# Routing weights spread over the partitions by DMA and multiplied in by GpSimd

**Trace summary.** The page is one execution under the profiler, slowest core; times in us unless marked ns, Lnnn a source line. Parts: engine busy times, 40 slices in busy tenths (PEclk is TensorE's granted clock), DMA queues, the critical chain, the costliest instruction groups (busy, mean ns, idle before and its releaser), DMA issues. The chain is left out here.

```text
span 4353.2 us, 52924 instructions
## 1 busy us (share of the span) xinstructions
PE 3686.2 (85%) x12710; PEld 1304.4 (30%) x12710; DVE 3496.3 (80%) x5399; ACT 2353.1 (54%) x3591; POOL 2101.7 (48%) x1358
## 2 busy tenths in 40 slices
PE   3888878888788887888886699999999969999999
PEld 0222222222222222222222133333333324444444
DVE  2998999989999899998981588788888857667766
ACT  2665566755666556665662166666666623333333
POOL 2877788777887788877881122122222210000000
PEclk7898888988889888998898599899989879999999
DMA  3111111111111111111110211111111100000000
GB/s 116 56 48 64 64 56 43 49 62 65 55 42 51 61 65 54 42 53 59 65 54 32 81 58 42 49 59 44 46 59 54 41 23 6 5 5 5 5 8 8
DMA packets 104363, 201.81 MB, mean 46 GB/s; under 512 B 7406, under 2 KB 30846, under 8 KB 103710
## 3 DMA queue, kind: packets, MB, share of 16 engines
q1 hardware_dynamic: 104094, 199.47, 13.3%
HBM read 161.22 MB, written 37.29 MB: 46 GB/s over the span
## 5 line engine op out<-in xcount | busy, mean ns | idle before, releaser
L1009 POOL TENSOR_TENSOR state<-state,c_rep 128x1024 f32<-128x1024 f32 x512 | 1203.4, 2359 | 414.6 <-DVE state L854 388.2
L854 DVE TENSOR_TENSOR_SCAN state<-decay,p_drive 128x1024 f32<-128x1024 f32 x512 | 1170.7, 2287 | 57.2 <-DVE p_drive L846 17.2
L1692 DVE TENSOR_REDUCE row_max<-p_scores 128x1 f32<-128x512 f32 x1088 | 685.5, 679 | 160.2 <-PE p_scores L1438 158.4
L1586 ACT ACTIVATE probs_T<-p_scores_T 128x512 f32<-128x512 f32 x1024 | 563.6, 597 | 342.6 <-PE p_scores_T L1456 337.9
L687 ACT ACTIVATE decay<-dt_rep,a_neg 128x511 f32<-128x511 f32 x1030 | 672.6, 711 | 111.1 <-DVE state L854 102.9
L846 DVE TENSOR_TENSOR p_drive<-dtu_rep,p_b 128x1024 f32<-128x1024 f32 x512 | 627.0, 1225 | 91.4 <-DMA dtu_rep<-dt_scratch 29.3
L450 PE MATMUL p_y<-state,w 128*32 128x512 f32 x2064 | 618.3, 682 | 0.0
L439 PE MATMUL p_b<-b_parts,pick_b 128*128 128x512 bf16 x514 | 218.5, 426 | 341.0 <-DVE p_drive L846 339.8
L1438 PE MATMUL p_scores<-k_stack,q_stack 72*128 72x512 bf16 x1088 | 454.4, 430 | 31.2 <-DMA q_stack<-q_k_scratch 20.3
L1456 PE MATMUL p_scores_T<-q_stack,k_stack 75*128 75x512 bf16 x1024 | 413.1, 413 | 56.3 <-DMA q_stack<-minus_max_parts 44.7
L706 ACT ACTIVATE ffn_raw<-p_ffn,w 128x512 f32<-128x512 f32 x208 | 142.4, 685 | 500.5 <-PE p_ffn L510 250.5
(11 more groups left out here) (231 smaller groups left out, 4794.2 us busy)
## 6 DMA issues: line engine op xcount, KB each, us to landing
c_rep<-c_scratch SPq DMA_DIRECT2D x136, 256.0 KB
dt_rep<-dt_scratch SPq DMA_DIRECT2D x132, 256.0 KB
dtu_rep<-dt_scratch SPq DMA_DIRECT2D x132, 256.0 KB
k_stack<-q_k_scratch SPq DMA_DIRECT2D x216, 96.0 KB
q_stack<-q_k_scratch SPq DMA_DIRECT2D x216, 96.0 KB
dt_scratch<-dt_dtu SPq DMA_DIRECT2D x34, 512.0 KB, 5.4
q_k_scratch<-q_k_parts SPq DMA_DIRECT2D x36, 384.0 KB, 2.8
w<-w_in SPq DMA_DIRECT2D x1, 4456.0 KB, 14.4
```

The lines of the kernel that those rows point to most:

```text
L854: nc.vector.tensor_tensor_scan(flat(pair(hs, j)), flat(pair(dA, j)), flat(p_dr[:, :, :]), 0.0, ALU.mult, ALU.add).then_inc(scanned.sem, 1)
L1009: nc.gpsimd.tensor_tensor(pair(hs, j), pair(hs, j), crep[:, j % NG0, :].unsqueeze(1).broadcast_to([P, 2, T]), ALU.mult)\
L1586: nc.scalar.activation(pt[:, i % RP, :], p_st[i % 2][:, :], ACT.Exp).then_inc(exped.sem, 1)
L1692: nc.vector.tensor_reduce(mx[:, j, h:h + 1], p_s[i % 3][:, :], AX.X, ALU.max).then_inc(maxed.sem, 1)
```

**Timings so far.**

| | before |
|---|---|
| median of three runs | 4353.52 us (4337.27 to 4358.25) |
| profiled execution | 4354.97 us, span 4353.2 us |
| expert stage, 3700 to 3800 us: busy of 100 us | PE 100.00, DVE 69.31, ACT 31.95, POOL 5.07 |
| granted clock of PE there; DMA rate | 1.00 (2.4 GHz); 6 GB/s |
| one step: `exp_in` normalized at 3807.67 and again at 3857.32 us | 49.65 us |

**Reference program.**

```python
logits = tokens @ router_weight.T                 # 32 experts, H = 128, I = 64
scores = sigmoid(logits); sfc = scores + router_bias
# top 2 of 4 groups by the sum of each group's two best, then top 4 experts
topk_w = scores of the 4 chosen; topk_w = topk_w / (topk_w.sum(-1) + 1e-20) * 2.5
hidden = silu(tokens @ gate_w[e].T) * (tokens @ up_w[e].T)      # every expert e
mixed  = sum over the chosen e of topk_w[e] * (hidden @ down_w[e].T)
shared = the same form, one net of width 128, unweighted
return mixed + shared
```

**Modification.** The turned weights stay fp32 on 32 partitions (`route_w_T`), are stored to DRAM (64 KB), and come back by 16 DMAs per step, each with two experts' rows repeated 64 times over the 128 partitions (256 KB). The host orders the rows of gate, up and down so that the two experts of a pair take turns on the partitions. GpSimd multiplies the weights into the Silu output, before VectorE multiplies gate and up. The bf16 split is gone; gate, up, `gated` and `hidden` have three buffers each; `kth_best`, `choose` and `weights` run one iteration earlier, and the turn of the weights at iteration 9 instead of 12. GpSimd's two square-root pieces per step have places in its sequence.

```diff
-    hid = sb("hidden", [P, RHID, T])
+    wT = sb("route_w_T", [EX, 2, T])
+    w_rep = sb("route_rep", [P, 2, ET, T])
+
+
+
+    R = 3
+    HALF = ET // 2
+    sg = sb("gated", [P, R, T])
+    hid = sb("hidden", [P, R, T])
     dT = sb("mixed_T", [P, T])
     fo = sb("mixed", [P, TJ, D])
 
-    p_g = [pb(f"p_gate{k}", [P, T]) for k in range(2)]
-    p_u = [pb(f"p_up{k}", [P, T]) for k in range(2)]
-    p_w = [pb(f"p_route{k}", [P, T]) for k in range(2)]
+    p_g = [pb(f"p_gate{k}", [P, T]) for k in range(R)]
+    p_u = [pb(f"p_up{k}", [P, T]) for k in range(R)]
     p_d = pb("p_down", [P, T])
...
 
+    def before(signal, s, n):
+
+        return signal.at(s, n + 1 - R) if n >= R else signal.at(s - 1, min(MT, MT - R + 1 + (n + 1) % R))
+
     @block.sync
     def _(sp):
-        for s in range(NB):
+        prime(sp, "sync")
+
+        def save_weights(s, b):
+            sp.wait_ge(w_copied.sem, w_copied.at(s))
+            for k in range(2):
+                sp.wait_ge(w_here[k].sem, w_here[k].at(s - 2))
+            sp.dma_start(route_scratch[b], wT[:, b, :]).then_inc(w_saved.sem, 16)
+
+        def spread_weights(s, b, n):
+
+            if n == 0:
+                sp.wait_ge(w_saved.sem, w_saved.at(s))
+                sp.wait_ge(weighted.sem, weighted.at(s - 2))
+            rows = route_scratch[b, PAIR * n:PAIR * (n + 1), :].unsqueeze(0).broadcast_to([EH, PAIR, T])
+            sp.dma_start(w_rep[:, b, n, :], rows).then_inc(w_here[n // HALF].sem, 16)
+
+        def store(s):
             sp.wait_ge(added.sem, added.at(s))
             sp.dma_start(out[s].rearrange("(j p) d -> p j d", p=P),
                          xr[:, TJ * (s + FRONT):TJ * (s + FRONT + 1), :]).then_inc(stored, 16)
+
+        for s in range(NB):
+            save_weights(s, s % 2)
+            for n in range(ET):
+                spread_weights(s, s % 2, n)
+            if s >= 2:
+                store(s - 2)
+        for s in range(NB - 2, NB):
+            store(s)
+        for k in range(2):
+            sp.wait_ge(w_here[k].sem, w_here[k].at(NB - 1))
+        sp.wait_ge(w_saved.sem, w_saved.at(NB - 1))
         sp.wait_ge(stored, 16 * NB)
...
             for j in range(TJ):
-                last = nc.tensor.matmul(p_m[0:NTE, j * P:(j + 1) * P],
-                                        wp[:, j, :, :].rearrange("p k e -> p (k e)"), ident_b[:, :],
-                                        start=True, stop=True)
+                last = nc.tensor.transpose(p_m[0:EX, j * P:(j + 1) * P], wt[:, j, :], ident)
             last.then_inc(w_turned.sem, 1)
 
         def gate_up(s, b, n):
-            k = (n + b) % 2
-            pe.wait_ge(gated.sem, gated.at(s, n - 1))
-            nc.tensor.matmul(p_g[k][:, :], W("gate", MT, P)[:, n, :], xT[:, b, :], start=True, stop=True)\
+            pe.wait_ge(gated.sem, before(gated, s, n))
+            nc.tensor.matmul(p_g[n % R][:, :], W("gate", MT, P)[:, n, :], xT[:, b, :], start=True, stop=True)\
                 .then_inc(gate_ready.sem, 1)
-            pe.wait_ge(upped.sem, upped.at(s, n - 1))
-            nc.tensor.matmul(p_u[k][:, :], W("up", MT, P)[:, n, :], xT[:, b, :], start=True, stop=True)\
+            pe.wait_ge(upped.sem, before(upped, s, n))
+            nc.tensor.matmul(p_u[n % R][:, :], W("up", MT, P)[:, n, :], xT[:, b, :], start=True, stop=True)\
                 .then_inc(up_ready.sem, 1)
-
-        def spread_w(s, b, n):
-
-            if n == 0:
-                pe.wait_ge(w_copied.sem, w_copied.at(s))
-            pe.wait_ge(weighted.sem, weighted.at(s, n - 1))
-            nc.tensor.matmul(p_w[n % 2][:, :], pick[:, n, :], wT[:, b, :], start=True, stop=True)\
-                .then_inc(w_ready.sem, 1)
 
         def down(s, n):
             if n == 0:
                 pe.wait_ge(d_read.sem, d_read.at(s - 1))
-            if n < ET:
-                pe.wait_ge(weighted.sem, weighted.at(s, n + 1))
-            else:
-                pe.wait_ge(upped.sem, upped.at(s))
-            nc.tensor.matmul(p_d[:, :], W("down", MT, D)[:, n, :], hid[:, n % RHID, :],
+            pe.wait_ge(upped.sem, upped.at(s, n + 1))
+            nc.tensor.matmul(p_d[:, :], W("down", MT, D)[:, n, :], hid[:, n % R, :],
                              start=(n == 0), stop=(n == MT - 1)).then_inc(down_done.sem, 1)
...
-            if n == 12:
+            if n == 9:
...
         def w_copy(s, b):
             act.wait_ge(w_turned.sem, w_turned.at(s))
-            act.wait_ge(w_ready.sem, w_ready.at(s - 2))
-            nc.scalar.activation(wT[:, b, :], p_m[0:NTE, :], ACT.Copy).then_inc(w_copied.sem, 1)
-
-        def silu(s, b, n):
-            k = (n + b) % 2
+            act.wait_ge(w_saved.sem, w_saved.at(s - 2))
+            nc.scalar.activation(wT[:, b, :], p_m[0:EX, :], ACT.Copy).then_inc(w_copied.sem, 1)
+
+        def silu(s, n):
             act.wait_ge(gate_ready.sem, gate_ready.at(s, n + 1))
-            act.wait_ge(upped.sem, upped.at(s, n - 1))
-            nc.scalar.activation(sg[:, k, :], p_g[k][:, :], ACT.Silu).then_inc(gated.sem, 1)
+            act.wait_ge(upped.sem, before(upped, s, n))
+            nc.scalar.activation(sg[:, n % R, :], p_g[n % R][:, :], ACT.Silu).then_inc(gated.sem, 1)
...
             dve.wait_ge(routed.sem, routed.at(s, 17))
+            dve.wait_ge(w_turned.sem, w_turned.at(s - 1))
             nc.vector.tensor_tensor(wt[:, :, :], sc[:, :, :], over[:, :, :], ALU.mult).then_inc(routed.sem, 1)
...
-        def split(s):
-
-            for k in range(PARTS):
-                dve.wait_ge(split_done.sem, split_done.at(s, 2 * k))
-                if k == 0:
-                    dve.wait_ge(routed.sem, routed.at(s, 22))
-                    dve.wait_ge(w_turned.sem, w_turned.at(s - 1))
-                if k == PARTS - 1:
-                    nc.vector.tensor_copy(wp[:, :, k, :], wt[:, :, :]).then_inc(routed.sem, 1)
-                    continue
-                nc.vector.tensor_copy(wp[:, :, k, :], wt[:, :, :]).then_inc(split_done.sem, 1)
-                dve.wait_ge(split_done.sem, split_done.at(s, 2 * k + 1))
-                nc.vector.tensor_tensor(wt[:, :, :], wt[:, :, :], wp[:, :, k, :], ALU.subtract)\
-                    .then_inc(split_done.sem, 1)
-
-        def multiply_up(s, b, n):
-            k = (n + b) % 2
+        def multiply_up(s, n):
             dve.wait_ge(up_ready.sem, up_ready.at(s, n + 1))
-            dve.wait_ge(gated.sem, gated.at(s, n + 1))
-
-            dve.wait_ge(down_done.sem, down_done.at(s, n - 2) if n >= RHID else
-                        down_done.at(s - 1, MT - 1 if n == 0 else MT))
-            nc.vector.tensor_tensor(hid[:, n % RHID, :], p_u[k][:, :], sg[:, k, :], ALU.mult)\
+            if n < ET:
+                dve.wait_ge(weighted.sem, weighted.at(s, n + 1))
+            else:
+                dve.wait_ge(gated.sem, gated.at(s))
+
+            dve.wait_ge(down_done.sem, before(down_done, s, n))
+            nc.vector.tensor_tensor(hid[:, n % R, :], p_u[n % R][:, :], sg[:, n % R, :], ALU.mult)\
                 .then_inc(upped.sem, 1)
-
-        def weigh(s, n):
-            dve.wait_ge(upped.sem, upped.at(s, n + 1))
-            dve.wait_ge(w_ready.sem, w_ready.at(s, n + 1))
-            nc.vector.tensor_tensor(hid[:, n % RHID, :], hid[:, n % RHID, :], p_w[n % 2][:, :], ALU.mult)\
-                .then_inc(weighted.sem, 1)
...
                 group_ranks(s)
+            if n == 6:
+                kth_best(s)
             if n == 7:
-                kth_best(s)
+                choose(s)
             if n == 8:
-                choose(s)
-            if n == 9:
                 weights(s)
-            if n == 10:
-                split(s)
...
 
+        def weigh(s, b, n):
+            pool.wait_ge(gated.sem, gated.at(s, n + 1))
+            if n % HALF == 0:
+                pool.wait_ge(w_here[n // HALF].sem, w_here[n // HALF].at(s))
+            nc.gpsimd.tensor_tensor(sg[:, n % R, :], sg[:, n % R, :], w_rep[:, b, n, :], ALU.mult)\
+                .then_inc(weighted.sem, 1)
+
         rstd(0, 0, x_stats, x_rstd)
-        with pool.Fori(0, NB) as s:
-            rstd(s + 1, 0, x_stats, x_rstd)
-            rstd(s - 1, 1, fo_stats, fo_rstd)
+        with pool.Fori(0, NB // 2) as m:
+            for b in range(2):
+                s = 2 * m + b
+                for n in range(MT):
+                    if n < ET:
+                        weigh(s, b, n)
+                    if n == 0:
+                        rstd(s + 1, 0, x_stats, x_rstd)
+                    if n == 11:
+                        rstd(s - 1, 1, fo_stats, fo_rstd)
...
+    in_turns = lambda a: a.reshape(ET, PAIR, EH, D).transpose(0, 2, 1, 3).reshape(EX * EH, D)
...
+    route_scratch = nc.dram_tensor("route_scratch", (2, EX, T), F32).ap()
```

(50 more changed lines are left out.)

**Effect.** Change in run time: +2.1%.

The changed kernel took 4444.56 us (median of 4, 4424.23 to 4447.89) against 4350.17 us beside it: ratio 1.0212, 95% interval 1.0182 to 1.0242. It is slower beyond doubt; the interval leaves open whether by more than 2%. The profiled execution has a span of 4443.3 us, 90.1 us over that of before.

The account below looks back on a forecast made before the run. The prediction took the weights' round trip through DRAM to bound the last stage at 55.5 us a step against 49.65. Fifteen steps of 5.8 us plus some 20 for the first gave +105 us: 4455 us, between 4370 and 4520.

Parts of the forecast that it names:

- The main step under it: Last stage: the weights' round trip through DRAM becomes the new bound, a loop of about 56 us a step against 49.65.
- The predicted step of 55.5 us: Last stage: the loop of about 56 us a step, put at 55.5 after allowing for slack, against 49.65 before.
- TensorE would need about 46 us a step: Last stage: without the sixteen spreading products TensorE gains about 3.5 us a step, with a slightly dearer turn of the weights.
- TensorE waits 2.7 us at the turn of the weights: Iteration 9: weights ready near 3830.1, TensorE there near 3827.4; the 2.7 us wait eats most of the gain.
- 1.2 us of GpSimd's latency: Routing chain in the last stage: GpSimd's multiplication stands 1.2 us longer in front before the weights are ready.
- The round trip through DRAM closes a loop of 56 us: Last stage: normalization, routing, turn and copy, store and eight loads make about 56 us a step, against 49.65.
- the rate of the spreading loads, 100 GB/s: Loads of 256 KB in the last stage: 2.6 us each, 21 us for eight, 23 with landing.
- 9 + 21.5 + 1.1 + 2 + 23: Loop in us: to the next normalization 9, routing 21.5, turn and copy 1.1, store 2, eight loads with landing 23.
- First step: 20 us predicted: Last stage's first step: nothing to hide its loads behind, some 20 us more.
- With loads twice as fast the round trip hides, the wait at the turn shrinks and 2 us a step are won, 4325 us: Strongest rival, last stage: loads run alone at twice the rate, 2 us a step won, 4325 us; chance of faster 0.12.
- The sum: Whole kernel: fifteen steps of 5.8 us, 87 us, plus some 20 us for the first step, given as +105 us.

**Why the prediction was right in its time and wrong in one main step.**

The predicted time, 4455 us, lies 10 us above the measured 4444.6, and the direction and the size of the loss were right. The main step under it was not, and that the time came out is luck: a cost that was not there (loads too slow to hide) stood in for costs that were left out (held-up VectorE operations and the lower clock). The predicted step of 55.5 us met one of 54.44 for other reasons.

- **Main cause of the slowdown, as the runs show it:** GpSimd's multiplication of 128x512 fp32 values, 1.29 us, sixteen times a step, makes late the chain of small VectorE operations that computes the routing weights, and TensorE, which had no idle time, waits for it. With this multiplication cut to 4 of 512 tokens, and all else left, the kernel took 4305.9 us instead of 4444.6, against 4347.1 for the kernel before. With a multiplication of full size that nobody waited for, it took 4374.7 us. So of 139 us, 69 come with GpSimd at work beside VectorE, and 70 more with its result awaited by VectorE (68 and 66 by the ratios 0.9904, 1.0061 and 1.0212 to the kernel before). How much is due to each depends on which is taken away first: of the 3.8 us by which the routing chain of the changed kernel is longer than with the small multiplication, about 2.9 are four held-up VectorE operations.
- **"TensorE would need about 46 us a step": right.** The kernel with the 4-token multiplications runs steps of 46.45 us, 2.9 under the 49.35 of before (where steps of 49.05 and 49.65 us took turns; the prediction read one of the longer). The gain was there; it was given back.
- **"TensorE waits 2.7 us at the turn of the weights": right in kind, too small, and wrongly made up.** It is 4.0 us a step. The prediction made it of a late chain and 1.2 us of GpSimd's latency. With the small multiplication, which spares 1.07 us of that latency, the wait was 0.4 us, so chain and latency come to an estimated 1.5 us. What the prediction did not have is contention: VectorE operations with both inputs in SBUF lasted until GpSimd's running multiplication ended (1.355 us on average instead of 0.284 for one, 1.003 for another of 0.284), about 2.9 us a chain. The last stage of the profile before could not show this, as GpSimd was busy for 5 us in 100 there. The first stage does: a VectorE operation with two SBUF inputs of 128x1024, started beside a GpSimd multiplication, took 2.53 us and ended 1.08 us after that one; with one input in PSUM a multiplication of the same size takes 1.23 us. The Trainium skill (SBUF — State Buffer, section "SBUF: two separate sides") says that VectorE and GpSimd share a port pair under an exclusive lock, and that a VectorE operation with two SBUF inputs contends with a GpSimd operation that reads SBUF. By that rule, the traces agree: those operations stretched to GpSimd's end, and the multiplication with one PSUM input kept 0.69 us.
- **The clock was left out.** After the 4.0 us of idle TensorE, the next three products ran at the lower clock, 1.2 GHz, and cost 2.3 us more a step; the mean granted clock of the stage fell from 1.00 to 0.95. The turn itself took 0.82 us at that clock, against 0.45 with the small multiplication. Another 1.3 us a step went to the turn of the normalized input, whose normalization stands on VectorE behind multiplications that wait for GpSimd, and 0.3 to a down product; the prediction had neither. The 3.6 us of wait that the small multiplication takes away (4.0 less 0.4), with 2.3, 0.4, 1.3 and 0.3, make 7.9 of the 8.0 us that separate 54.44 from 46.45 us.
- **"The round trip through DRAM closes a loop of 56 us": wrong.** The step that failed is the rate of the spreading loads, 100 GB/s, taken from the loads of the first stage. They ran at up to 400 GB/s, the eight that the next step needs first were there in an estimated 10 us and not 23 (sixteen were issued in 10.25 us, so eight in 5.1, and one landed 4.8 us after its issue), and in 16 steps GpSimd waited for a load once, in the first. With 10 us in the place of 23 the prediction's own terms (9 + 21.5 + 1.1 + 2 + 23, which make 56.6) come to 43.6 us, less than a step of the kernel before, so the loop does not bind. Turning the weights three iterations later, with the loads starting later, made the kernel faster (4401.2 us). The stage-one loads have an outermost dimension of 4, these have 64. With 2, when the two experts of a pair were put one after the other on the partitions again, the same loads fell to 50 GB/s and the kernel took 5096.6 us. The Trainium skill (DMA: Bandwidth & Descriptors, section "Rules for kernel authors") says that an outermost dimension smaller than 16 confines a DMA to at most that many engines. By that rule, 2, 4 and 16 of 16 engines should give rates of 1 to 2 to 8, and the traces agree, with 50, 100 and 400 GB/s. The sign was in the profile of before: at 100 GB/s the 16 DMA engines were busy for 2 tenths on average, so they were not what was full.
- **First step: 20 us predicted, 9 measured.** The loads were faster, which fits (at 50 GB/s that step grew by 42 us), but no run takes it apart. Another 4.5 us came at the end.
- **"With loads twice as fast the round trip hides, the wait at the turn shrinks and 2 us a step are won, 4325 us": half met.** The loads were fast and did hide. The wait did not shrink but grew to 4.0 us, by the held-up operations, and the clock came on top, so 5.1 us a step were lost.
- **The sum is loose by a few us:** fifteen steps of 5.8 us and 20 us for the first make 107 and not 105, and 105 on the 4353.5 of before is 4458.5 and not 4455. Measured were 5.1 us a step.

What stays open is how much of the 43 us won by turning later could be won further: there the same late chain held up the down product for up to 1.9 us, the turn of the normalized input still waited 1.3 us a step, and no kernel was run in which the routing pieces lie further apart.

**What to carry to other kernels.**

Work moved to an idle engine is paid for in latency and in what that engine holds up: ask which operations of the other engine lie beside it, where their inputs and results live, and whether a chain of them ends in front of an engine without slack. Take a DMA's rate only from one of the same shape, and read the engines' busy share beside the rate. On a TensorE that never idles, each wait of a few microseconds is to be counted with the products behind it at the lower clock.

**What the hardware showed that was not expected.**

- A VectorE operation of 16 values per partition took 0.86 instead of 0.19 us beside a GpSimd multiplication. What an operation loses depends less on its own size than on how much of the multiplication is left when it starts: one of 16 values lost 0.67 us, ones of 128 values lost 0.72 and 1.07.
- A wait of 1.9 us was followed by products at half clock as well as one of 4.0 us (starts 1.71 us apart after the down product at 4151.39 us), though not always: in 3700 to 3800 us of the kernel with the later turn TensorE also waited 1.9 us before a down product (3733.95), and the mean granted clock was 1.00.
- The rate of a spreading load changed eightfold, 50 to 400 GB/s, with the order of two dimensions of one access pattern.
